# A stencil and adapter kernel on one core: the sum of two stencil terms made by an accumulating transfer instead of by VectorE and TensorE

## The chip, the cores and the metric

One core of a Trainium2 chip. The metric is the device time of one launch in microseconds (us), the median of the runs; the profile is one execution of the same program.

## What is computed

The input x has 32 batches of 512 x 512 numbers in float32. Each batch goes through two layers:

```python
Af = A_grid[None] * f[:, None]
Bf = B_grid[None] * f[:, None]
gradv_Af = _grad(Af[:, 0], 1) + _grad(Af[:, 1], 2)
gradvv_Bf = _grad2(Bf[:, 0], 1) + _grad2(Bf[:, 1], 2) + _grad(_grad(Bf[:, 2], 2), 1) + _grad(_grad(Bf[:, 2], 1), 2)
df = -gradv_Af + gradvv_Bf * 0.5
x = jnp.maximum(f + df * dt[:, None, None], 0.0)
...
hidden = gelu(x @ down_W.T + down_b)
hidden = hidden @ expert_W[idx].T + expert_b[idx] + domain_emb[idx]
x = hidden @ up_W.T + up_b + x
return (x - mu) * jax.lax.rsqrt(var + LN_EPS) * ln_gamma + ln_beta
```

The first layer takes differences along rows and columns of products with fixed grids, with other weights at the edges. The second is an adapter with one expert per batch and a layer norm over the 512 columns.

## The kernel before

**Tiling.** A batch lies in SBUF with four rows (t = 0 to 3) in each of the 128 partitions. The stencil is made in two halves h of 256 columns, so one pass over a half has 128 x 1,024 elements. Each half has five terms: C (the batch times the weights of the point itself), Yp and Ym (neighbours along the columns), U and V (neighbours along the rows). D is the column difference of Z, the product of u (the batch times its dt) with a third grid; it is a part of both row terms, as U + D and V = u_ps - D, since the mixed derivative is a row difference of a column difference.

**Who makes what.** VectorE (`row_terms`, L711): Z from `u_ps` in PSUM (L727) and, in half 0, one further column of Z from `u` in SBUF (L725); U (L734); D (L739 in half 0, L741 in half 1), whose edge column is the sum of a few products (L744, L745, then `edges_done`); the product into `u_ps` (L746); C of half 1 (L749); U + D of the first 128 columns (L755, in place in U); V (L757). After them comes the layer norm of earlier batches: `centre` (L778) at the end of a half, `finish` (L792) between Z and U, which needs `rstd`. A pair is two of the four row groups of a batch; in half h of batch b `finish` serves pair 2b + h - 5, `centre` pair 2b + h - 4.

GpSimd (`products`, L285), once per half: `inverse_deviation` (L315), three tiny operations that end in rstd of the pair 2b + h - 5 (L318, L320, L322); the edge parts (L303, L304); Ym (L307); Yp (L309); in half 0 also C (L312). The last of them counts `y_done`.

TensorE (`stencil`, L518) adds the terms of 128 columns (c = 0 to 3, two for each half) in one bank of PSUM by transposes against a shifted identity: C, the row ghosts, Yp, Ym, U, D, V, four transposes for each term. D has no transposes for c = 0, where U already holds it. It waits for `y_done` and `uv_done` of the half first. Between the halves come the matmuls of the adapter for the batch before (`up`), after them those of this batch (`down`, L577).

ScalarE copies the banks to xT (L449), makes `u` (L360), `u_ps` (L368) and the weights W (L379), the statistics of the layer norm (L423 to L429), xbT (L470) and the gelu hT (L473). SyncE's queue holds the loads of f (1 MB per batch, two batches ahead, after `uv_done` and `y_done` of the batch), the stores of 512 KB and the load of the expert's matrix. GpSimd and its queue issue no transfers.

**Order.** Every engine runs its own list of instructions in order; semaphores tie them. All tiles of the terms (U, V, Yp, Ym, C, D) have one buffer per half, and the next batch's half waits for `x_ready`, TensorE's last transpose of it. The same order holds for all batches but the first two and the last; in batch 2, half 1, the first `finish` stands.

Of the kernel before, what the change touches and what calls it, by code (L numbers as in the profile page):

```python
# [5 lines left out]
def stencil_adapter_kernel(nc, x, dt_b, expert_id, A_grid, B_grid, down_W, down_b, up_W, up_b,  # L6
# [16 lines left out]
    ALU, ACT, AX = mybir.AluOpType, mybir.ActivationFunctionType, mybir.AxisListType  # L23
# [3 lines left out]
    P = 128  # L27
    T = S // P
# [18 lines left out]
    with ctx:  # L47
        def sb(name, shape, dt=fp32):
            return ctx.enter_context(nc.sbuf_tensor(name, shape, dt))
# [4 lines left out]
        def sem(name):  # L54
            return ctx.enter_context(nc.semaphore(name))
# [6 lines left out]
        ident, shift_up, shift_down = wide[:, 2:P + 2], wide[:, 3:P + 3], wide[:, 1:P + 1]  # L62
# [12 lines left out]
        f = sb("f", [P, 2, T, DD])  # L75
        u = sb("u", [P, 2, T, DD])
        one = sb("one", [P, 1])
        U, V, Yp, Ym, C = (sb(n, [P, 2, T, H]) for n in ("U", "V", "Yp", "Ym", "C"))
        Z = sb("Z", [P, T, DD])
        D = sb("D", [P, 2, T, H])  # L80
# [44 lines left out]
        s = {n: sem(n) for n in names.split()}  # L125
        grid_in = {n: sem(f"grid_in_{n}") for n in ("A0", "B0", "A1", "B1", "B2")}
        f_in = [sem(f"f_in{k}") for k in range(2)]
        comb_in = [sem(f"comb_in{k}") for k in range(2)]

        comb_stored = [sem(f"comb_stored{k}") for k in range(R)]  # L130
# [2 lines left out]
        def known(n, least=1):  # L133

            return not isinstance(n, int) or n >= least
# [130 lines left out]
        @block.gpsimd  # L266
        def _(pool):
            pool.memset(wide[:, :], 0.0).then_inc(s["seeded"], 1)
            for tile, value in ((minus_half, -0.5), (one_over_d, 1.0 / DD), (eps, EPS), (one, 1.0)):
                pool.memset(tile[:, :], value).then_inc(s["seeded"], 1)  # L270
            pool.wait_ge(s["seeded"], 1)

            for n, first in enumerate((2, P + 2, 2 - P)):
                if n:
                    pool.wait_ge(s["wide_ready"], n)
                pool.affine_select(out=wide[:, :], in_=wide[:, :], compare_op=ALU.not_equal, fill=1.0,
                                   base=first, pattern=[[-1, P + 4]], channel_multiplier=1).then_inc(s["wide_ready"], 1)

            pool.wait_ge(s["half_ready"], 2)
            pool.tensor_tensor(out=c_c[:, :, :], in0=halfX.rearrange("p a b d -> p (a b) d"), in1=halfY.rearrange("p a b d -> p (a b) d"),  # L280
                               op=ALU.add).then_inc(s["sum_ready"], 1)

            pool.wait_ge(s["coef_ready"], 4)

            def products(b, k, h):  # L285

                J = slice(H * h, H * h + H)
                pool.wait_ge(s["u_ready"], b + 1)
                if known(b):

                    pool.wait_ge(s["x_ready"], (b - 1) * CB + (2 * h + 2))

                q = pair_of(b, k, h, 5)
                if q:
                    inverse_deviation(*q)

                e4, e3 = (slice(0, 4), slice(0, 3)) if h == 0 else (slice(DD - 4, DD), slice(DD - 3, DD))
                if known(b):

                    pool.wait_ge(s["edges_done"], (b - 1) * 2 + (h + 1))  # L300
                elif h == 0:
                    pool.wait_ge(s["edge_ready"], EDGE_OPS)
                pool.tensor_tensor(out=yg_part[:, h, :, :], in0=u[:, k, :, e4], in1=c_yghost[:, h, :, :], op=ALU.mult)  # L303
                pool.tensor_tensor(out=de_part[:, h, :, :], in0=u[:, k, :, e3], in1=c_dedge[:, h, :, :], op=ALU.mult).then_inc(s["edge_parts"], 1)  # L304

                a, lo, n = (1, 0, H - 1) if h == 0 else (0, H - 1, H)
                pool.tensor_tensor(out=Ym[:, h, :, a:a + n], in0=u[:, k, :, lo:lo + n], in1=c_ym[:, :, lo:lo + n], op=ALU.mult)  # L307
                lo, n = (1, H) if h == 0 else (H + 1, H - 1)
                last = pool.tensor_tensor(out=Yp[:, h, :, 0:n], in0=u[:, k, :, lo:lo + n], in1=c_yp[:, :, lo:lo + n], op=ALU.mult)  # L309
                if h == 0:  # L310
                    pool.wait_ge(s["w_ready"], b * 2 + 1)
                    last = pool.tensor_tensor(out=C[:, h, :, :], in0=f[:, k, :, J], in1=W[:, :, :], op=ALU.mult)  # L312
                last.then_inc(s["y_done"], 1)

            def inverse_deviation(q, n):  # L315

                pool.wait_ge(s["squares_done"], q * 2 + 2)
                pool.tensor_tensor(out=var[:, n, :], in0=squares[:, n, :], in1=one_over_d[:, :], op=ALU.mult).then_inc(s["var_done"], 1)  # L318
                pool.wait_ge(s["var_done"], q + 1)
                pool.tensor_tensor(out=var_eps[:, n, :], in0=var[:, n, :], in1=eps[:, :], op=ALU.add).then_inc(s["ve_done"], 1)  # L320
                pool.wait_ge(s["ve_done"], q + 1)
                pool.tensor_tensor(out=rstd[:, n, :], in0=var_eps[:, n, :], in1=minus_half[:, :], op=ALU.pow).then_inc(s["rstd_ready"], 1)  # L322

            def body(b, k):
                for h in range(2):
                    products(b, k, h)

            all_batches(pool, body)
            for q in range(2 * NB - 5, 2 * NB):
                inverse_deviation(q, q % 4)  # L330
# [149 lines left out]
        def _(pe):  # L480
# [37 lines left out]
            def stencil(b, k, h):  # L518

                pe.wait_ge(s["y_done"], b * 2 + (h + 1))  # L520
                pe.wait_ge(s["uv_done"], b * 2 + (h + 1))
                for c in (2 * h, 2 * h + 1):
                    if c >= 2:

# [4 lines left out]
                    bank, cols, loc = x_ps[(c + k) % 2], slice(c * P, c * P + P), slice((c % 2) * P, (c % 2) * P + P)  # L529

                    def add(term, t_out, place=ident, start=False, stop=False):
                        return pe.matmul(bank[:, t_out * P:t_out * P + P], term, place, start=start, stop=stop,  # L532
                                         is_transpose=True, skip_group_check=True)
# [12 lines left out]

                    for t in range(T):
                        add(U[:, h, t, loc], (t - 1) % T, shift_up if t == 0 else ident)
                    if c:
                        for t in range(T):  # L550
                            add(D[:, h, t, loc], (t - 1) % T, shift_up if t == 0 else ident)

                    for t in range(T):
                        last = add(V[:, h, t, loc], (t + 1) % T, shift_down if t == T - 1 else ident, stop=(t == T - 1))
                    last.then_inc(s["x_ready"], 1)
# [36 lines left out]
        def _(dve):  # L592
# [118 lines left out]
            def row_terms(b, k, h):  # L711
# [5 lines left out]
                n = b * 2 + h  # L717
# [31 lines left out]
                    dve.tensor_tensor(out=C[:, h, :, :], in0=f[:, k, :, J], in1=W[:, :, :], op=ALU.mult)  # L749
                dve.wait_ge(s["d_done"], n + 1)  # L750
                dve.wait_ge(s["edges_done"], n + 1)
                if h == 0:

                    dve.wait_ge(s["xp_done"], n + 1)
                    dve.tensor_tensor(out=U[:, h, :, 0:P], in0=U[:, h, :, 0:P], in1=D[:, h, :, 0:P], op=ALU.add)  # L755
                dve.wait_ge(s["xm_done"], n + 1)
                dve.tensor_tensor(out=V[:, h, :, :], in0=u_ps[:, :, :], in1=D[:, h, :, :], op=ALU.subtract).then_inc(s["uv_done"], 1)  # L757

# [83 lines left out]
```

## Time and profile before

| | us |
|---|---|
| median of 3 runs | 749.9 (749.34 to 751.05) |
| span of the profiled execution, first to last instruction | 748.3 |
| TensorE matmul busy in it | 653.9 (87%) |
| VectorE busy | 712.2 (95%) |
| ScalarE busy | 568.2 (76%) |
| GpSimd busy | 517.2 (69%) |
| mean busy share of the DMA engines for SyncE's and ScalarE's queue | 34.2% |

The profiled execution's own device time isn't listed; its span is 1.6 us below the median of the runs. The busy shares are means over the whole span. Start-up, with the grids and the experts' matrices, fills about the first 60 us; from there on the batches follow at an even pace. The start-to-start distance of two instructions of an engine is a better measure than their lengths, as the ends of one and the start of the next overlap by some 0.08 us.

### The profile page before, as it was taken

To read this page: it belongs to the slowest core of one execution; us is meant where nothing else is said; L and a number is where in the kernel's file an instruction comes from. 1 tells how busy PE (TensorE), PEld (TensorE's weight loads), DVE (VectorE), ACT (ScalarE), POOL (GpSimd) and SP (SyncE) were. 2 spreads that over 40 slices of the span, in tenths; PEclk is the share of its full clock that TensorE was granted. 3 is DMA by queue.
4 is the path that set the end of the run, shared out by engine and by line. 5 is a ranking of instruction groups with operands and counts; after the bars stand their busy time and mean duration, and the time that the engine had idled before them with its cause. 6 is when DMAs were issued, how large, how long until landed. Compare 5 with 4: busy or idle time off the path is not lost. (4 is left out here: it accounts for less than half of the span.)

```text
span 748.3 us, 13582 instructions
## 1 busy us (share of the span) xinstructions
PE 653.9 (87%) x4273; PEld 504.2 (67%) x4273; DVE 712.2 (95%) x885; ACT 568.2 (76%) x1069; POOL 517.2 (69%) x493
## 2 busy tenths in 40 slices
PE   2367999999999999999999999999999999999994
PEld 1127777667676776677777776677777766767772
DVE  5967899999999999999999999999999999999975
ACT  3555798777777887777778977777779877777674
POOL 2625777777887777778877777778777777788721
PEclk9988999999999999999999999999999999999998
DMA  7984123323323233233232332232323332323122
GB/s 309 239 267 157 57 99 128 128 74 124 126 98 115 95 126 126 82 114 126 98 122 88 126 126 95 101 126 98 126 88 122 126 108 88 126 110 115 37 119 85
DMA packets 29153, 90.29 MB, mean 121 GB/s; under 512 B 7721, under 2 KB 8272, under 8 KB 24400
## 3 DMA queue, kind: packets, MB, share of 16 engines
q1 hardware_dynamic: 28848, 89.55, 34.2%
q10 hardware_dynamic: 288, 0.52, 0.2%
q8 instruction: 9, 0.15, 0.1%
q14 instruction: 8, 0.07, 0.0%
HBM read 51.74 MB, written 38.31 MB: 120 GB/s over the span
## 5 line engine op out<-in xcount | busy, mean ns | idle before, releaser
L368 ACT ACTIVATE u_ps<-f,dts 128x1024 f32<-128x1024 f32 x64 | 71.5, 1118 | 121.4 <-DVE V L757 121.4
L318 POOL TENSOR_TENSOR var<-squares,one_over_d 128x2 f32<-128x2 f32 x64 | 40.9, 640 | 166.4 <-PE x_ps L532 143.2
L309 POOL TENSOR_TENSOR Yp<-u,c_yp 128x1024 f32<-128x1024 f32 x64 | 153.1, 2391 | 0.0
L307 POOL TENSOR_TENSOR Ym<-u,c_ym 128x1020 f32<-128x1020 f32 x64 | 151.3, 2363 | 0.0
L567 PE MATMUL y_ps<-comb,hT 128*128 128x512 f32 x256 | 131.1, 594 | 0.8 <-ACT hT L473 0.8
L532 PE MATMUL x_ps<-wide,C 128*128 128x128 f32 x512 | 79.4, 277 | 51.0 <-ACT hT L473 47.6
L577 PE MATMUL x_ps<-xT,downT 128*128 128x512 f32 x256 | 115.2, 593 | 0.7 <-ACT xT L449 0.7
L532 PEld LDWEIGHTS x_ps<-wide,C 128*128 128x128 f32 x512 | 60.0, 141 | 75.3 <-ACT hT L473 54.7
L569 PEld LDWEIGHTS y_ps<-wide,xbT 128*128 128x128 f32 x512 | 64.1, 140 | 67.5 <-issue 67.5
L778 DVE SCALAR_TENSOR_TENSOR y_ps<-y_ps,neg_mean,gamma 128x512 f32<-128x512 f32 x128 | 90.2, 751 | 4.0 <-ACT spent L429 3.9
L792 DVE SCALAR_TENSOR_TENSOR g<-y_ps,rstd,beta 128x512 f32<-128x512 f32 x128 | 89.4, 739 | 2.2 <-POOL rstd L322 2.1
L429 ACT ACTIVATE spent<-y_ps,neg_mean 128x512 f32<-128x512 f32 x128 | 86.8, 683 | 2.1
L727 DVE TENSOR_TENSOR Z<-u_ps,c_z 128x1024 f32<-128x1024 f32 x64 | 77.7, 1213 | 6.4 <-ACT u_ps L368 6.4
L449 ACT ACTIVATE xT<-x_ps 128x512 f32<-128x512 f32 x128 | 72.9, 597 | 13.5 <-PE x_ps L532 13.5
L532 PE MATMUL x_ps<-wide,Yp 128*128 128x128 f32 x512 | 81.8, 282 | 0.0
L312 POOL TENSOR_TENSOR C<-f,W 128x1024 f32<-128x1024 f32 x32 | 79.7, 2492 | 0.0
L470 ACT ACTIVATE xbT<-xT,comb 128x512 f32<-128x512 f32 x124 | 78.9, 707 | 0.0
L379 ACT ACTIVATE W<-c_c,one,dts 128x1024 f32<-128x1024 f32 x64 | 78.6, 1228 | 0.0
L746 DVE TENSOR_TENSOR u_ps<-u_ps,c_xm 128x1024 f32<-128x1024 f32 x64 | 78.1, 1221 | 0.0
L757 DVE TENSOR_TENSOR V<-u_ps,D 128x1024 f32<-128x1024 f32 x64 | 77.8, 1216 | 0.0
L577 PEld LDWEIGHTS x_ps<-xT,downT 128*128 128x128 f32 x256 | 46.1, 190 | 46.8 <-issue 45.9
L734 DVE TENSOR_TENSOR U<-u_ps,c_xp 128x1024 f32<-128x1024 f32 x64 | 77.6, 1212 | 0.0
(103 smaller groups left out, 1438.2 us busy)
## 6 DMA issues: line engine op xcount, KB each, us to landing
f<-in_x_dram SPq DMA_DIRECT2D x32, 1024.0 KB, 4.8
out_dram<-g SPq DMA_DIRECT2D x64, 512.0 KB, 2.7
comb<-comb_dram SPq DMA_DIRECT2D x32, 258.0 KB, 2.7
comb_dram<-staged SPq DMA_DIRECT2D x18, 258.0 KB, 2.8
c_xp<-in_L_cond_B_grid_dram SPq DMA_DIRECT2D x1, 1024.0 KB, 4.9
c_xm<-in_L_cond_A_grid_dram SPq DMA_DIRECT2D x1, 1024.0 KB, 6.9
c_yp<-in_L_cond_B_grid_dram SPq DMA_DIRECT2D x1, 1024.0 KB, 9.0
c_ym<-in_L_cond_A_grid_dram SPq DMA_DIRECT2D x1, 1024.0 KB, 11.0
```

The lines of the kernel that those rows point to most:

```text
L307: pool.tensor_tensor(out=Ym[:, h, :, a:a + n], in0=u[:, k, :, lo:lo + n], in1=c_ym[:, :, lo:lo + n], op=ALU.mult)
L309: last = pool.tensor_tensor(out=Yp[:, h, :, 0:n], in0=u[:, k, :, lo:lo + n], in1=c_yp[:, :, lo:lo + n], op=ALU.mult)
L312: last = pool.tensor_tensor(out=C[:, h, :, :], in0=f[:, k, :, J], in1=W[:, :, :], op=ALU.mult)
L379: act.activation(W[:, :, :], c_c[:, :, H * h:H * h + H], ACT.Identity, bias=one[:, :], scale=dts[:, k:k + 1]).then_inc(s["w_ready"], 1)
L429: act.activation(spent[:, j, :], y_ps[2 * (n % 2) + j][:, :], ACT.Square, bias=neg_mean[:, n, j:j + 1], accum_out=squares[:, n, j:j + 1]). ...
L470: act.activation(xbT[:, c, :], xT[:, c, :], ACT.Identity, bias=comb[:, k, DD + c:DD + c + 1]).then_inc(s["xb_ready"], 1)
L532: return pe.matmul(bank[:, t_out * P:t_out * P + P], term, place, start=start, stop=stop, is_transpose=True, skip_group_check=True)
L567: pe.matmul(y_ps[t][:, :], hT[:, t * P:t * P + P], comb[:, k, 0:DD], start=True, stop=False, skip_group_check=True)
L577: last = pe.matmul(x_ps[(CB + k) % 2][:, :], downT[:, c, :], xT[:, c, :], start=(c == 0), stop=(c == CB - 1))
L746: dve.tensor_tensor(out=u_ps[:, :, :], in0=u_ps[:, :, :], in1=c_xm[:, :, J], op=ALU.mult).then_inc(s["xm_done"], 1)
L778: dve.scalar_tensor_tensor(out=y, in0=y, scalar=neg_mean[:, n, j:j + 1], in1=gamma[:, :], op0=ALU.add, op1=ALU.mult).then_inc(s["g_done"], 1)
L792: last = dve.scalar_tensor_tensor(out=g[:, n, j, :], in0=y_ps[2 * (n % 2) + j][:, :], scalar=rstd[:, n, j:j + 1], in1=beta[:, :], op0=ALU. ...
```

## The change

U + D is made for all 256 columns of each half by a transfer from SBUF to SBUF that GpSimd issues and that adds D to what stands in U (512 KB of D for each half). VectorE's sum L755 and the twelve transposes of D per batch go. The transfer is issued behind Yp; ahead of Yp GpSimd now waits for `xp_done` (U), `edges_done` and `d_done` of the same half. TensorE waits for the transfer (`u_summed[h]`) at the start of the half.

```diff
+        u_summed = [sem(f"u_summed{h}") for h in range(2)]
...
                 pool.tensor_tensor(out=Ym[:, h, :, a:a + n], in0=u[:, k, :, lo:lo + n], in1=c_ym[:, :, lo:lo + n], op=ALU.mult)
+
+                pool.wait_ge(s["xp_done"], b * 2 + (h + 1))
+                pool.wait_ge(s["edges_done"], b * 2 + (h + 1))
+                pool.wait_ge(s["d_done"], b * 2 + (h + 1))
                 lo, n = (1, H) if h == 0 else (H + 1, H - 1)
                 last = pool.tensor_tensor(out=Yp[:, h, :, 0:n], in0=u[:, k, :, lo:lo + n], in1=c_yp[:, :, lo:lo + n], op=ALU.mult)
+                pool.dma_start(U[:, h, :, :].rearrange("p t y -> p (t y)"), D[:, h, :, :].rearrange("p t y -> p (t y)"),
+                               accum_op=ALU.add).then_inc(u_summed[h], 16)
                 if h == 0:
...
                 pe.wait_ge(s["uv_done"], b * 2 + (h + 1))
+                pe.wait_ge(u_summed[h], b * 16 + 16)
...
                     for t in range(T):
                         add(U[:, h, t, loc], (t - 1) % T, shift_up if t == 0 else ident)
-                    if c:
-                        for t in range(T):
-                            add(D[:, h, t, loc], (t - 1) % T, shift_up if t == 0 else ident)
-
                     for t in range(T):
                         last = add(V[:, h, t, loc], (t + 1) % T, shift_down if t == T - 1 else ident, stop=(t == T - 1))
...
                 dve.wait_ge(s["edges_done"], n + 1)
-                if h == 0:
-
-                    dve.wait_ge(s["xp_done"], n + 1)
-                    dve.tensor_tensor(out=U[:, h, :, 0:P], in0=U[:, h, :, 0:P], in1=D[:, h, :, 0:P], op=ALU.add)
                 dve.wait_ge(s["xm_done"], n + 1)
```

GpSimd's list before, in the loop over the batches, from Ym of half 0 to Ym of half 1 (in brackets the semaphores that an instruction waits for; the rows without a tile are the registers' arithmetic and the waits):

```order
L307 TENSOR_TENSOR Ym<-u,c_ym 128x4x255
L309 TENSOR_TENSOR Yp<-u,c_yp 128x1024
L311 REGISTER_ALU
L312 TENSOR_TENSOR C<-f,W 128x1024 [waits w_ready]
L291 REGISTER_ALU [waits u_ready]
L317 ISA [waits x_ready]
L318 TENSOR_TENSOR var<-squares,one_over_d 128x2 [waits squares_done]
L319 REGISTER_ALU
L320 TENSOR_TENSOR var_eps<-var,eps 128x2 [waits var_done]
L322 TENSOR_TENSOR rstd<-var_eps,minus_half 128x2 [waits ve_done]
```

The same stretch now. The first large pass behind Ym, Yp, has the new waits, and the transfer stands between Yp and C, ahead of the steps to rstd (the line numbers are 5 to 7 higher):

```order
L308 TENSOR_TENSOR Ym<-u,c_ym 128x4x255
L310 REGISTER_ALU
L314 TENSOR_TENSOR Yp<-u,c_yp 128x1024 [waits d_done,edges_done,xp_done]
L315 DMA U<-D 128x1024
L319 TENSOR_TENSOR C<-f,W 128x1024 [waits w_ready]
L292 REGISTER_ALU [waits u_ready]
L324 ISA [waits x_ready]
L325 TENSOR_TENSOR var<-squares,one_over_d 128x2 [waits squares_done]
L326 REGISTER_ALU
L327 TENSOR_TENSOR var_eps<-var,eps 128x2 [waits var_done]
L329 TENSOR_TENSOR rstd<-var_eps,minus_half 128x2 [waits ve_done]
```

Yp, C, rstd and all that follows them on GpSimd now stand behind the wait for VectorE's edge sum, where before they waited for nothing of this half.

VectorE's list before, half 0, from D to V:

```order
L739 TENSOR_TENSOR D<-Z 128x4x255 [waits z_done]
L744 TENSOR_REDUCE Ym<-yg_part 128x4 [waits edge_parts]
L745 TENSOR_REDUCE D<-de_part 128x4
L746 TENSOR_TENSOR u_ps<-u_ps,c_xm 128x1024
L755 TENSOR_TENSOR U<-U,D 128x4x128 [waits xp_done,edges_done,d_done]
L757 TENSOR_TENSOR V<-u_ps,D 128x1024 [waits xm_done]
```

And now:

```order
L743 TENSOR_TENSOR D<-Z 128x4x255 [waits z_done]
L748 TENSOR_REDUCE Ym<-yg_part 128x4 [waits edge_parts]
L749 TENSOR_REDUCE D<-de_part 128x4
L750 TENSOR_TENSOR u_ps<-u_ps,c_xm 128x1024
L757 TENSOR_TENSOR V<-u_ps,D 128x1024 [waits xm_done,edges_done,d_done]
```

Only the sum in U is gone; V follows the product into u_ps.

## Rows read from the trace of the kernel before

**Rows 1.** Busy us in six stretches of 100 us, from 100 to 700: their sum.
```profile
sum 600.00, PE 554.60 PEld 432.92 DVE 600.00 ACT 480.49 POOL 449.07; mean PE 92.43 PEld 72.15 DVE 100.00 ACT 80.08 POOL 74.84
```

**Rows 2.** Timeline of VectorE: start us, us, engine, line, operation, output<-inputs, count.
```profile
402.04 1.75 DVE L725 TENSOR_TENSOR Z<-u,c_z 128x4 f32<-128x4 f32 x1
...
407.29 2.25 DVE L739 TENSOR_TENSOR D<-Z 128x1020 f32<-128x1020 f32 x1
...
409.54 0.15 DVE L745 TENSOR_REDUCE D<-de_part 128x4 f32<-128x12 f32 x1
409.61 1.22 DVE L746 TENSOR_TENSOR u_ps<-u_ps,c_xm 128x1024 f32<-128x1024 f32 x1
410.74 0.68 DVE L755 TENSOR_TENSOR U<-U,D 128x512 f32<-128x512 f32 x1
411.34 1.21 DVE L757 TENSOR_TENSOR V<-u_ps,D 128x1024 f32<-128x1024 f32 x1
...
414.92 1.40 DVE L792 SCALAR_TENSOR_TENSOR g<-y_ps,rstd,beta 128x512 f32<-128x512 f32 x2
...
417.37 1.21 DVE L741 TENSOR_TENSOR D<-Z 128x1020 f32<-128x1020 f32 x1
...
418.65 1.22 DVE L746 TENSOR_TENSOR u_ps<-u_ps,c_xm 128x1024 f32<-128x1024 f32 x1
...
420.91 1.22 DVE L757 TENSOR_TENSOR V<-u_ps,D 128x1024 f32<-128x1024 f32 x1
...
423.36 1.75 DVE L725 TENSOR_TENSOR Z<-u,c_z 128x4 f32<-128x4 f32 x1
```

**Rows 3.** Timeline of GpSimd (POOL), same columns, idle time before in brackets.
```profile
399.85 0.20 POOL L318 TENSOR_TENSOR var<-squares,one_over_d 128x2 f32<-128x2 f32 x1 [5.03 <-PE x_ps L532]
...
401.05 0.22 POOL L303 TENSOR_TENSOR yg_part<-u,c_yghost 128x16 f32<-128x16 f32 x1
...
401.40 2.37 POOL L307 TENSOR_TENSOR Ym<-u,c_ym 128x1020 f32<-128x1020 f32 x1
403.72 2.39 POOL L309 TENSOR_TENSOR Yp<-u,c_yp 128x1024 f32<-128x1024 f32 x1
406.05 2.41 POOL L312 TENSOR_TENSOR C<-f,W 128x1024 f32<-128x1024 f32 x1
408.40 1.20 POOL L318 TENSOR_TENSOR var<-squares,one_over_d 128x2 f32<-128x2 f32 x1
...
409.94 0.69 POOL L322 TENSOR_TENSOR rstd<-var_eps,minus_half 128x2 f32<-128x2 f32 x1
```

**Rows 4.** Timeline of VectorE early on, the same operation while GpSimd is idle.
```profile
61.42 0.16 DVE L725 TENSOR_TENSOR Z<-u,c_z 128x4 f32<-128x4 f32 x1
```

**Rows 5.** DMA issues: output<-input, queue, count, KB each, median us to landing.
```profile
f<-in_x_dram SPq DMA_DIRECT2D x32, 1024.0 KB, 4.8
out_dram<-g SPq DMA_DIRECT2D x64, 512.0 KB, 2.7
```

**Rows 6.** Timeline of SyncE's queue: the issue of a 1 MB load.
```profile
401.00 0.36 SPq L250 DMA_DIRECT2D f<-in_x_dram  x1
```

**Rows 7.** Timeline of ScalarE (ACT).
```profile
405.88 0.60 ACT L449 ACTIVATE xT<-x_ps 128x512 f32<-128x512 f32 x1
...
408.26 0.60 ACT L449 ACTIVATE xT<-x_ps 128x512 f32<-128x512 f32 x1
412.59 1.12 ACT L368 ACTIVATE u_ps<-f,dts 128x1024 f32<-128x1024 f32 x1 [3.73 <-DVE V L757]
```

**Rows 8.** Timeline of TensorE (PE), matmuls.
```profile
413.73 0.60 PE L532 MATMUL x_ps<-wide,C 128*128 128x128 f32 x4
...
415.22 0.60 PE L532 MATMUL x_ps<-wide,U 128*128 128x128 f32 x4
415.66 0.60 PE L532 MATMUL x_ps<-wide,V 128*128 128x128 f32 x4
417.95 0.66 PE L532 MATMUL x_ps<-wide,C 128*128 128x128 f32 x4 [1.69 <-ACT hT L473]
```

## The prediction

> **What bounds the kernel now.** I read the busy time by stretches first: between 100 and 700 us VectorE is busy all the time, and no other engine is [rows 1]. So the time is VectorE's period for one batch, times the batches. The timeline of VectorE gives that period: the one-column product of Z (L725) starts at 402.04 and again at 423.36, so 21.32 us [rows 2]. In it two instructions are much longer than their work. L725 makes four columns and takes 1.75 us, where an undisturbed one takes 0.16 [rows 4]. D of half 0 (L739) takes 2.25 us, that of half 1 (L741) 1.21, for the same 1,020 elements [rows 2]. The timeline of GpSimd says why: Ym runs from 401.40 to 403.77 and L725 ends at 403.79; C runs from 406.05 to 408.46 and D is done 1.08 after it [rows 2, 3]. In return the tiny product at 408.40 takes 1.20 us and ends as D does, where the one at 399.85 takes 0.20 [rows 3]. So a VectorE operation with two inputs in SBUF and one of GpSimd shut each other out, the later one waits; operations of VectorE with one input in PSUM run beside GpSimd at full speed. GpSimd has room: it stands 5.03 us per batch at the start of half 0 [rows 3], and TensorE waits 1.69 us per batch for hT [rows 8].
>
> **What goes.** The sum for the first 128 columns (L755) takes 0.60 from its start to the next one's, 410.74 to 411.34, on the bounding engine [rows 2]. Three groups of four transposes of D leave TensorE each batch; four of them take 0.44 (V starts 0.44 after U), so 1.3 us [rows 8]. TensorE isn't the bound, so I cost that at nothing for the time: it is only room for a later start.
>
> **What moves, on GpSimd.** Yp is now behind a wait for VectorE's U, D and edge sums of the same half. Before, Yp of half 0 started at 403.72 and GpSimd had C done at 408.46, the scale factor rstd of half 1 at about 410.6; VectorE needed it at 414.92 (L792) [rows 2, 3]. Now Yp starts after the edge sum ends (409.69 on the old clock), and behind it stand, in GpSimd's order, the issue of the transfer, C, the three steps to rstd, the edge parts and Ym of half 1. The old cover of 4 us is gone, and VectorE's L792 of half 1 becomes the one that waits.
>
> The one price that no row has is x, how long GpSimd is held by issuing a transfer. Lower end: 0.36 us, what SyncE's queue spends on a 1 MB load [rows 6]. Upper end: 2.4 us, a full pass over such a tile [rows 3]; writing 128 rows of descriptors shouldn't cost more than touching every element. This transfer reads D, reads U and writes U; three streams at 0.36 each are **1.08**, which I take. The Trainium skill (DMA: Bandwidth & Descriptors, specifications) gives about 1 us to the first byte on GpSimd's path; with 1.0 the period below would be 0.08 less, no run here shows it.
>
> **The new period, step by step.** VectorE without its shut-out times and without L755: 21.32 - (1.75 - 0.16) - (2.25 - 1.21) - 0.60 = **18.09**.
>
> - (a) Wait for rstd in half 1. GpSimd, from the edge sum's end: 0.04 to start, Yp 2.33, x, C 2.35, three steps 1.20 (399.85 to 401.05) = 5.92 + x [rows 3]. VectorE gets to L792 after the product into u_ps (1.13, 409.61 to 410.74) and V, centring and Z (411.34 to 414.92, 3.58), less the 0.08 by which L746 starts ahead of the edge sum's end: 4.63 [rows 2]. The wait is 1.29 + x = **2.37**.
> - (b) C of half 1 (L749, two SBUF inputs) comes 1.13 - 0.08 = 1.05 after the edge sum, while Yp of half 1 runs until 2.42. A shut-out ends some 0.13 before the other's reported end (D: 409.54 - 1.21 = 408.33 against 408.46). So **1.25**, where GpSimd now stands idle.
> - (c) D of half 1 is reached 2.45 after rstd (414.92 to 417.37); Ym of half 1, from 0.35 to 2.72 after it, holds it **0.1**.
> - (d) L725. Call E the end of Yp of half 1. VectorE: C from E-0.13 (1.13, as L746), then V and centring 2.45 (420.91 to 423.36): E+3.45. GpSimd: x, rstd 1.20, edge parts 0.35, so Ym starts at E+2.6 and lets go at E+4.84. Held **1.4**, as today. L739 is no longer held: C is done long before.
>
> Sum 18.09 + 2.37 + 1.25 + 0.1 + 1.4 = **23.2 us**, 1.9 more than now. rstd of a pair is first needed in half 1 of batch 2 (pair 0 is five halves back), so 30 of the 32 batches pay it; 30 x 1.9 = 57. On the profiled execution, span 748.3, this gives 805; the median of the runs lies 1.6 above that span, 749.9, so **807 us**. The first two batches and the tail I leave as they are; a last sum that lands late can add two or three us, and the range takes them.
>
> **Does the sum arrive in time?** The landing L is bounded by the 512 KB store, 2.7 us, and the 1 MB load, 4.8 [rows 5]; a transfer with two reads and a write is nearest to the latter. Where L matters is a loop: a stencil group 2.53 (413.73 to 416.26) [rows 8], ACT's copy, the scaling u, the second copy and u_ps (2.38 + 0.60 + 1.12) [rows 7], then on VectorE Z 1.13 (3.58 - 2.45) and L792 to the edge sum 3.8 (414.92 to 418.73) [rows 2], Yp 2.38 and handovers 0.1: 14.0 + x + L. It binds from L = 8.1 on. So the landing is hidden with 3 us over.
>
> **Rivals.**
> 1. *The transfer lands slowly* (the adding in the DMA engines is slow, or loads share them). For: nothing here shows an adding transfer. Against: the 4.8 us. With L = 14.4, three times that load, the loop is 29.5 us: 30 x 8.2 more, **995 us**. Chance 0.12.
> 2. *The issue holds GpSimd until the data has landed*, x = 4.8: (a) is 6.09, L792 of half 0 then waits 1.3 too (rstd at E+5.95 against E+4.68), (b) 1.25, two short holds 0.2, and L725 gets ahead of Ym: 26.9 us, **917 us**. Chance 0.05.
> 3. *VectorE's C of half 1 also shuts out the writing of descriptors*, which then ends at E+2.16. Ym starts at E+3.7, behind L725, so (d) falls away: 21.8 us, **764 us**. For: the mutual shut-out in rows 2 and 3. The Trainium skill (SBUF — State Buffer, who interferes with whom) speaks against it: such writing needs the write interface, a two-tensor operation takes only the read interface, which it calls inferred; by it the sum stays at 807. Chance 0.07.
> 4. *Not slower.* The shut-outs (b), (c), (d) don't come, since GpSimd starts its passes behind VectorE's two-input operations, and x is 0.36, so (a) is 1.65: 19.7 us, 1.6 less than now, **702 us**. The point from which it decides is 3.23 us of waits in a batch, the difference of 21.32 and 18.09. For: L741 and L749 run free today. Against: they do so only because GpSimd is idle then, and (a) alone takes half of that room. Chance 0.05.
>
> That the change doesn't do what it says (the sum made in the transfer) I see no sign of; it would show in rival 1.
>
> **How the numbers follow.** The forecast has 0.67; 0.04 is left for an order of shut-outs that I haven't drawn. Its own bounds: with x = 0.36, (a) 1.65, sum 22.5, 787 us. Term (d) grows with x as (a) does, up to x = 1.93, where L725 just gets ahead: 24.9, some 857 us; with x = 2.4 (d) is gone, 23.1. Downwards I go to 776 for holds that are shorter than drawn and part of rival 3, upwards to 868 for landings of 9 to 10 us and a longer tail. Left out are most of rivals 1, 2 and 3 and all of 4, about 0.2. Under 0.2% (1.5 us) a measurement of this kernel can't tell from no change. Faster 0.04, within it 0.01, slower 0.95.
>
> **What the changed profile should show.** GpSimd: about 5 us idle before Yp of half 0, released by VectorE's edge sum; the gap from Yp to C is x. VectorE: idle 2 to 3 us before L792 of half 1, released by GpSimd's rstd; C of half 1 some 2.4 us long, L725 still 1.5 or more, D of half 0 down to 1.21. TensorE waits for GpSimd's C or the sum with slack, and VectorE is no longer busy without a gap. It is wrong if L792 doesn't wait, if C of half 1 stays at 1.21, or if TensorE's wait for the transfer is what everything follows.

## The result, and the profile after

The changed kernel takes **801.95 us** (median of 4 runs, 800.71 to 803.59), the kernel before beside it 749.62 (749.05 to 751.05): ratio 1.0697, 95% interval 1.0671 to 1.0722. It is slower by 52.3 us; the prediction was 807. The profiled execution has a span of 801.7 us against 748.3, and 53.4 us over 30 batches are 1.78 us for each.

The busy time from 100 to 700 us, in the columns of [rows 1], here in one piece:

```profile
core 0: us, PE busy (x) PEld busy (x) DVE busy (x) ACT busy (x) POOL busy (x), PEclk, DMA share, GB/s
100.00:700.00 600.00, 510.67 (x3117) 392.78 (x3116) 542.88 (x626) 450.84 (x838) 428.42 (x443) 0.94 0.53 148
```

VectorE was busy for all 600 us and is now for 543, though the kernel is slower: holes have come into the engine that bounds it. Its timeline over one batch, columns as in [rows 2] (the lines are four higher up to L750, and `finish` is still L792):

```profile
404.88 1.44 DVE L729 TENSOR_TENSOR Z<-u,c_z 128x4 f32<-128x4 f32 x1
406.23 1.21 DVE L731 TENSOR_TENSOR Z<-u_ps,c_z 128x1024 f32<-128x1024 f32 x1
...
409.81 1.21 DVE L743 TENSOR_TENSOR D<-Z 128x1020 f32<-128x1020 f32 x1
...
411.09 1.22 DVE L750 TENSOR_TENSOR u_ps<-u_ps,c_xm 128x1024 f32<-128x1024 f32 x1
412.45 1.23 DVE L757 TENSOR_TENSOR V<-u_ps,D 128x1024 f32<-128x1024 f32 x1
...
414.90 1.22 DVE L731 TENSOR_TENSOR Z<-u_ps,c_z 128x1024 f32<-128x1024 f32 x1
418.18 1.41 DVE L792 SCALAR_TENSOR_TENSOR g<-y_ps,rstd,beta 128x512 f32<-128x512 f32 x2 [2.06 <-POOL rstd L329]
...
420.63 1.28 DVE L745 TENSOR_TENSOR D<-Z 128x1020 f32<-128x1020 f32 x1
421.84 0.16 DVE L748 TENSOR_REDUCE Yp<-yg_part 128x4 f32<-128x16 f32 x1
...
423.12 2.53 DVE L753 TENSOR_TENSOR C<-f,W 128x1024 f32<-128x1024 f32 x1
425.57 1.21 DVE L757 TENSOR_TENSOR V<-u_ps,D 128x1024 f32<-128x1024 f32 x1
...
428.02 1.43 DVE L729 TENSOR_TENSOR Z<-u,c_z 128x4 f32<-128x4 f32 x1
```

The period is 428.02 - 404.88 = 23.14 us, where [rows 2] had 21.32 (105.89 to 129.04 and 313.32 to 336.46 give 23.15 and 23.14). D of half 0 is down from 2.25 to 1.21, and L755 is gone. In their place L792 stands idle for 2.06, and C of half 1 (L753), 1.21 before, takes 2.53. GpSimd over the same batch:

```profile
411.31 2.37 POOL L314 TENSOR_TENSOR Yp<-u,c_yp 128x1024 f32<-128x1024 f32 x1 [5.02 <-DVE D L749]
413.61 0.92 POOL L315 DMA_DIRECT2D U<-D  x1
414.26 2.67 POOL L319 TENSOR_TENSOR C<-f,W 128x1024 f32<-128x1024 f32 x1
...
417.43 0.72 POOL L329 TENSOR_TENSOR rstd<-var_eps,minus_half 128x2 f32<-128x2 f32 x1
...
422.20 2.36 POOL L314 TENSOR_TENSOR Yp<-u,c_yp 128x1020 f32<-128x1020 f32 x1 [1.37 <-DVE D L749]
424.50 0.93 POOL L315 DMA_DIRECT2D U<-D  x1
425.15 0.55 POOL L325 TENSOR_TENSOR var<-squares,one_over_d 128x2 f32<-128x2 f32 x1
```

The row that ends VectorE's wait is rstd at 417.43. Followed back from it: C, the transfer's issue, Yp, and in front of Yp 5.02 us of idleness that VectorE's own edge sum ended. Before, about the same idle time (5.03, [rows 3]) lay *behind* all the large passes of a batch, in front of the small steps of the next one, and cost nobody anything. The waits of the whole run, the costliest of VectorE, GpSimd and TensorE (us in total, times, longest):

```profile
POOL Yp L314 <- DVE D L749: 203.8, 64, 18.4
...
PE x_ps L540 <- DMA U<-D: 99.0, 47, 3.7
...
DVE g L792 <- POOL rstd L329: 58.8, 34, 2.4
```

And the DMA issues, columns as in [rows 5]:

```profile
f<-in_x_dram SPq DMA_DIRECT2D x32, 1024.0 KB, 5.3
U<-D POOLq DMA_DIRECT2D x64, 512.0 KB, 4.9
```

### The profile page after: what moved, and what is told of

Read it like the earlier page. It is cut to its first block, busy times and chain, and to the rows that moved or that the text cites. A ratio compares the mean times of both kernels' runs of the same rounds, so it can differ in the third digit from the quotient of the medians.

```text
span 801.7 us, 12960 instructions
## 1 busy us (share of the span) xinstructions
PE 652.2 (81%) x3889; PEld 496.0 (62%) x3889; DVE 696.6 (87%) x853; ACT 576.3 (72%) x1069; POOL 532.2 (66%) x557
## 4 chain that ended last, share of the span: by engine, by line
DVE 30%; PE 21%; issue 16%; DMA 13%; POOL 13%; ACT 3%; SPq 3%; DVEq 1%; POOLq 1%; ACTq 0%
PE x_ps L540 14%; DMA U<-D 10%; DVE g L792 7%; DVE U L738 6%; POOL C L319 5%; DVE D L745 3%; DVE y_ps L778 3%; DVE Z L731 3%; PE x_ps L581 3%; DVE V L757 3%; DVE D L743 3%; POOL U L315 2%; DVE u_ps L750 2%; POOL rstd L329 2%; PE y_ps L571 2%
## 5 line engine op out<-in xcount | busy, mean ns | idle before, releaser
L540 PE MATMUL x_ps<-wide,C 128*128 128x128 f32 x512 | 89.8, 303 | 104.5 <-DMA U<-D 99.0
L540 PEld LDWEIGHTS x_ps<-wide,C 128*128 128x128 f32 x512 | 65.0, 154 | 135.5 <-issue 133.5
L792 DVE SCALAR_TENSOR_TENSOR g<-y_ps,rstd,beta 128x512 f32<-128x512 f32 x128 | 89.8, 742 | 58.9 <-POOL rstd L329 58.8
L456 ACT ACTIVATE xT<-x_ps 128x512 f32<-128x512 f32 x128 | 74.6, 595 | 58.0 <-PE x_ps L540 57.5
L540 PE MATMUL x_ps<-wide,Yp 128*128 128x128 f32 x512 | 89.6, 302 | 0.0
L319 POOL TENSOR_TENSOR C<-f,W 128x1024 f32<-128x1024 f32 x32 | 85.6, 2675 | 0.0
L540 PE MATMUL x_ps<-wide,Ym 128*128 128x128 f32 x512 | 85.0, 292 | 0.0
L540 PE MATMUL x_ps<-wide,U 128*128 128x128 f32 x512 | 84.4, 291 | 0.0
L540 PE MATMUL x_ps<-wide,V 128*128 128x128 f32 x512 | 82.4, 286 | 0.0
L753 DVE TENSOR_TENSOR C<-f,W 128x1024 f32<-128x1024 f32 x32 | 80.7, 2522 | 0.0
```

Of the source, the lines that this page charges most:

```text
L792: last = dve.scalar_tensor_tensor(out=g[:, n, j, :], in0=y_ps[2 * (n % 2) + j][:, :], scalar=rstd[:, n, j:j + 1], in1=beta[:, :], op0=ALU. ...
```

## The experiments

The theory on record: GpSimd's Yp, behind a wait for VectorE's edge sum, delays rstd and makes large passes of the two engines meet; the issue adds to that; the landing is hidden. The rivals are the landing, an issue that holds GpSimd for long, and a shut-out between C and the issue. Ratios are to the kernel before on the same chip.

### Cutting the change in its parts

**e1_waits_only** is the kernel before with the three waits alone:

```diff
                 pool.tensor_tensor(out=Ym[:, h, :, a:a + n], in0=u[:, k, :, lo:lo + n], in1=c_ym[:, :, lo:lo + n], op=ALU.mult)
+
+                pool.wait_ge(s["xp_done"], b * 2 + (h + 1))
+                pool.wait_ge(s["edges_done"], b * 2 + (h + 1))
+                pool.wait_ge(s["d_done"], b * 2 + (h + 1))
```

> The kernel before with nothing changed but the three waits ahead of GpSimd's Yp; no transfer, the sum L755 and the transposes of D stay. My theory (the cost is GpSimd's late Yp: VectorE's two-input operations meet it, and rstd comes late): VectorE's period is the floor 18.09, plus the sum 0.60 which now meets Yp of half 0 (1.25), plus C of half 1 behind Yp (1.3), plus L725 behind Ym (1.3): 22.5 to 22.8 us, so 785 to 795 us. L792 of half 1 hardly waits here, since the sum's hold covers it. Rival (the transfer is the cost: its issue, its landing, its traffic): about 750 us, as before.

Measured: 791.58 us, ratio 1.0543 (1.0511 to 1.0575), so 41.8 us slower with no transfer at all, inside the expected 785 to 795. Its VectorE timeline:

```profile
400.55 1.43 DVE L729 TENSOR_TENSOR Z<-u,c_z 128x4 f32<-128x4 f32 x1
...
407.89 1.99 DVE L759 TENSOR_TENSOR U<-U,D 128x512 f32<-128x512 f32 x1
409.80 1.21 DVE L761 TENSOR_TENSOR V<-u_ps,D 128x1024 f32<-128x1024 f32 x1
...
418.26 2.52 DVE L753 TENSOR_TENSOR C<-f,W 128x1024 f32<-128x1024 f32 x1
...
423.15 1.42 DVE L729 TENSOR_TENSOR Z<-u,c_z 128x4 f32<-128x4 f32 x1
```

Each operation of VectorE with two inputs in SBUF that comes soon after the edge sum now runs into Yp: the sum in U is 1.31 longer in start-to-start time (1.91 against 0.60), C 1.31. D of half 0 gives 1.04 back and the one-column product 0.32. 1.31 + 1.31 - 1.04 - 0.32 = 1.26, and the period is 22.60, 1.28 above that of before. The waits alone cost more than the transfer does (next run).

**e2_no_transfer** is the changed kernel without the transfer and TensorE's wait for it. D is left out of the upper row term.

```diff
-                pool.dma_start(U[:, h, :, :].rearrange("p t y -> p (t y)"), D[:, h, :, :].rearrange("p t y -> p (t y)"),
-                               accum_op=ALU.add).then_inc(u_summed[h], 16)
...
-                pe.wait_ge(u_summed[h], b * 16 + 16)
```

> The changed kernel without the transfer and without TensorE's wait for it; D is left out of the upper row term, so this part of the computation is missing. The waits ahead of Yp stay. My theory: only the 0.9 us for which the issue holds GpSimd goes, from the wait of L792 (2.1 to about 1.2); C of half 1 and L725 are held as in the changed kernel. Period 23.1 - 0.9 = 22.2 us, so about 774 us. Rival (landing and TensorE's waits for it set the pace): 750 us or less, since the landing of 4.9 us and 1.3 us of transposes are gone.

Measured: 774.11 us, ratio 1.0316 (1.0288 to 1.0343), period 22.17, as expected. L792's counterpart waits 1.10 instead of 2.06:

```profile
404.22 1.41 DVE L789 SCALAR_TENSOR_TENSOR g<-y_ps,rstd,beta 128x512 f32<-128x512 f32 x2 [1.10 <-POOL rstd L327]
...
409.16 2.52 DVE L750 TENSOR_TENSOR C<-f,W 128x1024 f32<-128x1024 f32 x1
...
414.06 1.43 DVE L726 TENSOR_TENSOR Z<-u,c_z 128x4 f32<-128x4 f32 x1
```

C and the one-column product are as long as in the changed kernel, so the transfer acts in one place alone, the wait for rstd, by 0.96 us. The prediction had counted the issue in term (d), the hold of the one-column product, as well. GpSimd right behind Yp of half 1 shows why it isn't there, first in e2, then in the changed kernel, where the issue runs from 424.50 to 425.15:

```profile
410.56 1.18 POOL L323 TENSOR_TENSOR var<-squares,one_over_d 128x2 f32<-128x2 f32 x1
411.82 0.20 POOL L325 TENSOR_TENSOR var_eps<-var,eps 128x2 f32<-128x2 f32 x1
```

```profile
425.15 0.55 POOL L325 TENSOR_TENSOR var<-squares,one_over_d 128x2 f32<-128x2 f32 x1
425.78 0.20 POOL L327 TENSOR_TENSOR var_eps<-var,eps 128x2 f32<-128x2 f32 x1
```

Without the issue the first tiny product meets VectorE's C and is held until C is done, 1.18 us instead of 0.20. With the issue it starts 0.65 later and is held until the same point. The second tiny product comes 1.26 us after Yp in e2 and 1.28 after it in the changed kernel: in half 1 the issue lies under VectorE's C.

The account of the change: the waits +41.8, the sum and the transposes taken away -17.5 (791.58 to 774.11), the transfer +27.8 (774.11 to 801.95), which is 0.93 us for each of 30 batches. The parts belong to this order of taking them: the sum taken away ends its own hold of 1.31, but uncovers the wait for rstd.

**e6_two_issues** adds to the changed kernel a second, plain transfer of 512 KB behind each:

```diff
+                if known(b) or h:
+                    pool.wait_ge(spare_in, (b * 2 + h) * 16)
...
+                pool.dma_start(spare[:, :], c_ym[:, 0:2, :].rearrange("p t y -> p (t y)")).then_inc(spare_in, 16)
```

> The changed kernel with a second transfer of 512 KB issued behind the first each time, a plain copy of a constant tile to a spare one, awaited by nobody but the next such issue. My theory: the issue's hold of 0.65 to 0.9 us counts twice, in the wait of L792 of half 1 and in L725's hold behind Ym: period 23.14 + 1.3 to 1.8, so 840 to 855 us. Rival (issuing is free, only the landing or the adding counts): 800 to 810 us. Should L725 get ahead of Ym instead, its hold of 1.3 goes and the period is about 22.6, 785 us.

Measured: 848.89 us, ratio 1.1282 (1.1213 to 1.1351). GpSimd, then VectorE:

```profile
415.71 0.93 POOL L318 DMA_DIRECT2D U<-D  x1
416.35 0.87 POOL L320 DMA_DIRECT2D spare<-c_ym  x1
416.92 2.66 POOL L323 TENSOR_TENSOR C<-f,W 128x1024 f32<-128x1024 f32 x1
```

```profile
406.20 2.13 DVE L733 TENSOR_TENSOR Z<-u,c_z 128x4 f32<-128x4 f32 x1
...
420.84 1.41 DVE L796 SCALAR_TENSOR_TENSOR g<-y_ps,rstd,beta 128x512 f32<-128x512 f32 x2 [2.71 <-POOL rstd L333]
```

One more issue moves what follows it by 0.57 us, the wait for rstd by 0.65 (2.71 against 2.06), and holds the one-column product 0.69 longer in this batch, 0.54 in most others (1.98 against 1.44). The time is inside the expected 840 to 855: this added issue is paid twice, in (a) and in (d), as VectorE's C covers no more than the first one. The first is paid once, in (a), by e2.

### Is the landing hidden?

**e11_late_wait** moves TensorE's wait for the transfer from the start of the half to just ahead of the first transposes of U, with V put before U:

```diff
                 pe.wait_ge(s["uv_done"], b * 2 + (h + 1))
-                pe.wait_ge(u_summed[h], b * 16 + 16)
...
                     for t in range(T):
-                        add(U[:, h, t, loc], (t - 1) % T, shift_up if t == 0 else ident)
+                        add(V[:, h, t, loc], (t + 1) % T, shift_down if t == T - 1 else ident)
+                    if c == 2 * h:
+                        pe.wait_ge(u_summed[h], b * 16 + 16)
                     for t in range(T):
-                        last = add(V[:, h, t, loc], (t + 1) % T, shift_down if t == T - 1 else ident, stop=(t == T - 1))
+                        last = add(U[:, h, t, loc], (t - 1) % T, shift_up if t == 0 else ident, stop=(t == T - 1))
```

> The changed kernel with nothing but that later wait of TensorE and U behind V. My theory (in the changed kernel the landing is hidden, TensorE's waits of 2 us per half cost nothing): 797 to 804 us, no change. Rival (TensorE's 99 us of waits for the transfer are part of the loss): 780 us or less.

Measured: 807.24 us, ratio 1.073 (1.0709 to 1.0752); the period is 23.15. TensorE's wait for the transfer, 99.0 us in all before, is nearly gone, and nothing is won:

```profile
PE x_ps L539 <- POOL C L319: 38.5, 28, 1.6
PEld x_ps L539 <- DMA U<-D: 14.9, 33, 0.7
```

So in the changed kernel the landing is under cover, and the rival (780 us or less) falls. The result is 3 us above my range of 797 to 804. The intervals of the two ratios just overlap, and the traces show where a difference can come from. In the changed kernel a wait for the landing sometimes makes TensorE itself late: at 628.41 it comes out of a wait of 2.56 us with four transposes at 1.11 us instead of 0.60, and GpSimd's small product at 635.04 waits 1.20 us for it. Ym then comes late, and the one-column product slips ahead of it: it is 0.15 to 0.18 long in 5 batches and 1.43 to 1.45 in 22. In two more Ym is only a little late and holds it for longer (2.02 and 2.27). GpSimd waits for TensorE at that place in just these seven batches. In e11 all 29 in the loop take 1.44 or more. The 28 batches from 105.89 to 749.70 take 643.81 us in the changed kernel, those from 108.64 to 756.67 in e11 648.03, 4.2 more; the spans of the two executions differ by 3.7.

**e3_c_behind_v** takes away two of the four terms of the loss in the changed kernel, (b) and (d), by an order of VectorE's list in which C of half 1 comes after V:

```diff
-                if h == 1:
-                    dve.wait_ge(s["w_ready"], b * 2 + 2)
-                    dve.tensor_tensor(out=C[:, h, :, :], in0=f[:, k, :, J], in1=W[:, :, :], op=ALU.mult)
...
-                dve.tensor_tensor(out=V[:, h, :, :], in0=u_ps[:, :, :], in1=D[:, h, :, :], op=ALU.subtract).then_inc(s["uv_done"], 1)
+                v_made = dve.tensor_tensor(out=V[:, h, :, :], in0=u_ps[:, :, :], in1=D[:, h, :, :], op=ALU.subtract)
+                if h == 1:
+                    dve.wait_ge(s["w_ready"], b * 2 + 2)
+                    v_made = dve.tensor_tensor(out=C[:, h, :, :], in0=f[:, k, :, J], in1=W[:, :, :], op=ALU.mult)
+                v_made.then_inc(s["uv_done"], 1)
```

> The changed kernel with VectorE's C of half 1 behind V instead of ahead of it; the same work, the transfer stays. My theory (mutual shut-out, a matter of which instructions meet): C then starts when Yp of half 1 is done, so its hold of 1.3 us goes; VectorE reaches L725 1.3 us earlier, ahead of Ym of half 0, so that hold of 1.3 goes too, against 0.2 for V behind the product it reads. Period 20.6 to 20.9, about 730 to 740 us, below the kernel before. L792 of half 1 still waits 2.1 us. Rival (VectorE is slowed by the transfers' traffic, or the landing sets the pace): 795 us or more. If the landing loop (14.0 + 0.9 + 4.9 = 19.8) is longer than I think, the period stays near 21.

Measured: 776.07 us, ratio 1.0352 (1.0321 to 1.0383). The two holds are gone (C 1.22, the one-column product 0.16), but only 26 us came of it, a miss of some 40. TensorE's timeline shows what is next:

```profile
410.61 0.60 PE L573 MATMUL y_ps<-wide,xbT 128*128 128x128 f32 x4
414.62 1.11 PE L540 MATMUL x_ps<-wide,C 128*128 128x128 f32 x4 [3.41 <-DMA U<-D]
...
417.55 1.06 PE L540 MATMUL x_ps<-wide,U 128*128 128x128 f32 x4
...
421.08 0.60 PE L540 MATMUL x_ps<-wide,Ym 128*128 128x128 f32 x4
```

It waits 3.41 us for the transfer, and four transposes that take 0.60 before the wait take 1.06 behind it, until about 421; the mean granted clock is 0.93 from 100 to 700 us. From 414.62 to 421.08 it needs 6.46 us for what takes it 3.42 in the other half (403.72 to 407.14). So this wait costs its length and then, at the lower of TensorE's two levels (1.2 instead of 2.4 GHz), 3.0 us more. VectorE waits in turn, for ScalarE's u_ps:

```profile
424.23 1.22 DVE L731 TENSOR_TENSOR Z<-u_ps,c_z 128x1024 f32<-128x1024 f32 x1 [4.03 <-ACT u_ps L375]
```

This comes in every second batch, and the periods alternate between 21.7 and 22.7 us, 22.2 on average. The 21.7 in the next expectation is the shorter of the two.

**e8_c_behind_v_unawaited** tells whether that was the landing. It is e3 with a transfer of the same kind and size into a spare tile, which nobody waits for in that half. D is left out of the upper row term.

```diff
-                pool.dma_start(U[:, h, :, :].rearrange("p t y -> p (t y)"), D[:, h, :, :].rearrange("p t y -> p (t y)"),
-                               accum_op=ALU.add).then_inc(u_summed[h], 16)
+                pool.dma_start(spare[:, :], c_ym[:, 0:2, :].rearrange("p t y -> p (t y)"),
+                               accum_op=ALU.add).then_inc(spare_in, 16)
...
-                pe.wait_ge(u_summed[h], b * 16 + 16)
```

> The run with C behind V once more, but the transfer adds a constant tile to a spare tile and TensorE doesn't wait for it; issue, bytes and adding stay, D is left out of the upper row term. Theory (in that run the landing loop, with TensorE's clock falling in its wait, was what kept the period at 21.7): now 18.1 + 0.5 (V behind its product, twice) + 2.1 (L792) = 20.8 us, about 735 us. Rival (traffic or the adding slows the engines): it stays at 776 us.

Measured: 740.04 us, ratio 0.9829 (0.9782 to 0.9876), period 20.81. The issue, the traffic and the order are those of e3, and 36 us are gone (39 by the ratios; I had expected 41): they were the wait for the landing, with the clock behind it.

**e10_c_behind_v_late_wait** is e3 with the late wait of e11, the edits of those two diffs together.

> The run with C behind V and the real transfer, with TensorE's wait for the sum moved from the head of the half to just ahead of the transposes of U, and these behind those of V. Theory (there the landing bound, and TensorE waited 3.4 us and then ran slowly): 1.9 us of transposes now run in the landing, the wait falls to 1.5 us or less, the clock holds, and VectorE's sum of terms sets the period, 20.8 to 21.0 us: 738 to 745 us, faster than the kernel before. Rival (the transfer costs by other means, its traffic on ScalarE's input f or its adding): 765 us or more.

Measured: **740.19 us**, ratio 0.9843 (0.9822 to 0.9865), the best complete kernel here, 1.6% under the kernel before, 62 us under the changed one and inside the expected range. TensorE still waits, later and shorter (1.62 us, where I had said 1.5 or less), and its transposes stay at 0.60; the mean granted clock from 100 to 700 us is 1.00:

```profile
401.17 0.66 PE L539 MATMUL x_ps<-wide,U 128*128 128x128 f32 x4 [1.62 <-DMA U<-D]
401.66 0.60 PE L539 MATMUL x_ps<-wide,C 128*128 128x128 f32 x4
```

VectorE's period is 20.81 (401.75 to 422.56); what is left in it is above all the wait for rstd:

```profile
401.75 1.21 DVE L744 TENSOR_TENSOR D<-Z 128x1020 f32<-128x1020 f32 x1
...
410.14 1.41 DVE L794 SCALAR_TENSOR_TENSOR g<-y_ps,rstd,beta 128x512 f32<-128x512 f32 x2 [1.59 <-POOL rstd L329]
...
418.90 0.16 DVE L730 TENSOR_TENSOR Z<-u,c_z 128x4 f32<-128x4 f32 x1
...
422.56 1.21 DVE L744 TENSOR_TENSOR D<-Z 128x1020 f32<-128x1020 f32 x1
```

Two orders that each gained less or nothing alone (e3 26 us, e11 none) gain 62 together, since each takes away what bounded the other.

**e7_before_c_behind_v** gives the kernel before the same order of V and C, by the diff of e3 (its sum in U stays where it was), to see how much of that gain is the order's.

> A control: the kernel before, no transfer, with VectorE's C of half 1 behind V. My theory (C of half 1 is held only where Yp of half 1 is late): nothing is gained, since it isn't held there; V waits 0.2 us behind the product that it reads, and the mutual holds may fall worse: 755 to 782 us. Rival (C behind V is better whatever GpSimd does, so the gain of 26 us in the changed kernel says nothing on holds): 740 us or less.

Measured: 746.37 us, ratio 0.993 (0.9907 to 0.9952): 0.7% of the 1.6%. I had expected a loss and had a rival for a large gain; it is neither. The one-column product slips ahead of Ym (0.16 long), but D of half 0 stays held (2.33, 2.25 before) and the sum in U now takes 1.57 instead of 0.68: the meeting with GpSimd moves on to the next operation with two inputs in SBUF.

### Moving the transfer instead

**e5_after_yp** puts the waits and the transfer behind Yp; a tiny product carries the waits:

```diff
-                pool.wait_ge(s["xp_done"], b * 2 + (h + 1))
...
                 last = pool.tensor_tensor(out=Yp[:, h, :, 0:n], in0=u[:, k, :, lo:lo + n], in1=c_yp[:, :, lo:lo + n], op=ALU.mult)
+                pool.wait_ge(s["xp_done"], b * 2 + (h + 1))
...
+                pool.tensor_tensor(out=mark[:, :], in0=eps[:, :], in1=eps[:, :], op=ALU.mult)
                 pool.dma_start(U[:, h, :, :].rearrange("p t y -> p (t y)"), D[:, h, :, :].rearrange("p t y -> p (t y)"),
```

> The changed kernel with Yp ahead of the waits (a tiny product carries them), the transfer and C of half 0 behind. My theory: L792 hardly waits (GpSimd 0.04 + 0.4 + 0.65 + 2.6 + 1.2 = 4.9 us from the edge sum, VectorE 4.9), C of half 1 and L725 are still held in part; but the sum of half 1 is issued 3 us after its edge sum, so the landing loop (stencil group, ScalarE, VectorE, landing 4.9), which the run with C behind V showed to bind, is near 22. Period 21.3 to 22.3, 750 to 780 us. Rival (only the waits' place counts, the landing is hidden): under 745 us.

Measured: 775.35 us, ratio 1.0298 (1.0249 to 1.0348). It is inside the expected range, and what was expected to bind does. The wait for rstd is down to 0.21, while C of half 1 takes 2.10 and D of half 0 2.31 again; then TensorE waits 4.36 us for the landing (until 421.11), with transposes at 1.06 behind it, and VectorE 2.63 for u_ps (until 430.42). Every second batch has such a wait. **e4_after_c** puts them behind C, the last large pass:

```diff
                 if h == 0:
...
+                pool.wait_ge(s["xp_done"], b * 2 + (h + 1))
...
+                pool.tensor_tensor(out=mark[:, :], in0=eps[:, :], in1=eps[:, :], op=ALU.mult)
+                pool.dma_start(U[:, h, :, :].rearrange("p t y -> p (t y)"), D[:, h, :, :].rearrange("p t y -> p (t y)"),
+                               accum_op=ALU.add).then_inc(u_summed[h], 16)
```

> The changed kernel with Yp and C made as early as in the kernel before and the waits, with a tiny product that carries them, and the transfer behind them. My theory: L792 doesn't wait and C of half 1 isn't held; D of half 0 is held again by C (1.04) and L725 by Ym (1.3 to 1.6): 18.09 + 0.2 + 1.04 + 1.5 = 20.8 to 21.0, so 735 to 745 us: the transfer then pays for itself. Rival (the transfer costs what it costs wherever it is issued): 795 us or more.

Measured: 771.43 us, ratio 1.0281 (1.0248 to 1.0315), 26 us or more above what I expected. TensorE waits 2.55 us for the landing and then runs at the lower level; it is behind, ScalarE's u_ps is late, and VectorE waits 1.36 for that. **e9_after_c_unawaited** is e4 with the spare transfer of e8 in place of the sum (D is left out of the upper row term):

> The run with the waits and the transfer behind C once more, with the transfer to a spare tile, not awaited by TensorE; D is left out of the upper row term. Theory (landing loop and TensorE's clock): 20.8 to 21.0 us, 738 to 745 us, as I had expected of the run with the real transfer. Rival: it stays at 771 us.

Measured: 754.72 us, ratio 1.0035 (1.0012 to 1.0058). So 17 us of e4's time are the landing's. The expectation (738 to 745) missed by 10 us. Two of the three holds in these rows I had counted in e4's sum, the third I had not:

```profile
407.81 1.48 DVE L734 TENSOR_TENSOR Z<-u,c_z 128x4 f32<-128x4 f32 x1
...
412.80 2.22 DVE L748 TENSOR_TENSOR D<-Z 128x1020 f32<-128x1020 f32 x1
...
422.47 1.69 DVE L750 TENSOR_TENSOR D<-Z 128x1020 f32<-128x1020 f32 x1
```

All three meet a GpSimd pass here. The last one, D of half 1, meets Yp of half 1, which met nothing in the kernel before; that is 0.48 us in each batch (1.69 against 1.21). GpSimd has five large passes of some 2.35 us in a batch of 21.1, and VectorE three large operations with two inputs in SBUF; an order that frees one pair made another meet, in this run as in e7.

## Why the prediction was right, and where its terms were off

The main mechanism held: late rstd and the shut-outs behind the new wait (e1), plus the issue (e2, e6), with the landing under cover (e11). One step of it, the issue in term (d), did not, and came out by luck. The terms, each as start-to-start time in the batch shown above:

| term | predicted | measured | from |
|---|---|---|---|
| floor | 18.09 | 18.09 | what is left of the period |
| (a) wait for rstd, half 1 | 2.37 | 2.15 | 418.18 - 414.90 - 1.13 |
| (b) C of half 1 held | 1.25 | 1.32 | 425.57 - 423.12 - 1.13 |
| (c) D of half 1 held | 0.1 | 0.08 | 421.84 - 420.63 - 1.13 |
| (d) one-column product held | 1.4 | 1.27 | 406.23 - 404.88 - 0.08 |
| V behind L750 | none | 0.23 | 412.45 - 411.09 - 1.13 |
| period | 23.2 | 23.14 | |

- **The issue x** was sized at 1.08. The next instruction starts 0.65 after it (413.61 to 414.26), and C's row is then 2.67 long instead of 2.41: 0.91 together, by e2 0.93 to 0.96 in the time. The 1.08 came out of three streams at SyncE's 0.36 each; nothing shows that the streams are what it counts. GpSimd's whole way from the edge sum's end to rstd is 6.95 us (411.17 to 418.12) against 7.00 in the prediction, since small steps that came out longer made up for it.
- **The issue in (d)** is the step that failed. The prediction has x ahead of Ym in this term too. By e2 it isn't there: without the issue, GpSimd's tiny product is held by VectorE's C for as long. Yp's end to Ym is 2.60 us (424.50 to 427.10) against 2.63 predicted, only because the hold that the prediction left out is about as long as the x that it put in. It is also not of one mind here: it lets (d) grow with x, but its 22.5 us for x = 0.36 and its 0.08 for x = 1.0 change (a) alone. By its own sum they would be 21.8 and 0.16.
- **A delay was missing.** L755 had also stood between the product into u_ps and V, which reads it. Without it V starts 1.36 after that product instead of 1.13. It costs nothing here: it lies ahead of L792, whose wait is shorter by as much. That is why (a) came out small; with this 0.23 it is 2.38 against 2.37.
- **Even batches.** I took 30 equal ones. In five of them (d) doesn't come, since TensorE is late, and in two it is longer (see e11): 636.42 to 704.62 are three batches of 22.7. Against equal batches that is 4 us less, most of the 5 us between 807 and 801.95.
- **The landing**, taken as 4.8 from the load of twice the size [rows 5], has a median of 4.9 (4.5 to 9.0). It is hidden, as said, in most batches; in the seven uneven ones it reaches GpSimd through TensorE's lower level. "3 us over" was a margin in a chain that I had drawn at the full clock. In e3, with the same landing, TensorE's wait and its lower level made that chain the bound. The loop of 14.0 + 0.9 + 4.9 = 19.8 us left out the 3.0 us that TensorE loses behind its wait; with them it is 22.8, near the longer of e3's two periods.
- **Rival 1** (slow landing) and **rival 2** (issue holds until landed) fall by the rows of the changed kernel: the landing is 4.9 and GpSimd goes on after 0.65. **Rival 4** falls with all four terms there, 4.82 us of waits against its limit of 3.23.
- **Rival 3** (C of half 1 shuts out the issue): the issue of half 1 at 424.50 has C beside it, which then really runs until 425.57, and the next instruction starts 0.65 later, as in half 0, where no such operation stands beside it (413.61 to 414.26). This row agrees with what the Trainium skill says (SBUF — State Buffer, who interferes with whom), that descriptor writing needs the write interface and a two-tensor operation takes the read interface only, there called inferred. In e9, C starts 0.49 into the issue of half 1 (403.74), and the next instruction comes 1.08 after it, at 404.82. That one had something else to wait for, ScalarE's last sum of squares, which ends 0.08 before:

```profile
404.54 0.20 ACT L442 ACTIVATION_READ_ACCUMULATOR spent<-y_ps,neg_mean 128x1 f32 x1
```

- The Trainium skill (DMA: Bandwidth & Descriptors, specifications) gives about 1 us to the first byte on GpSimd's path. That is another quantity than the 0.9 us that GpSimd itself loses here; when the first byte moved, no row here shows.

## What to carry to other kernels

Cost an edit that moves work to a DMA queue by the waits that its issue needs: they sit in the order of the issuing engine, and everything behind them inherits them. Here the waits alone cost 42 us and the transfer, by its issue, 28; the work taken away gave only 17 back. Where two engines shut each other out, removing a meeting moves it to the next pair, so draw both timelines for the whole period before counting a gain; and put the consumer's wait for the transfer directly ahead of the first instruction that needs it, with the order on the other engines set for it, and judge the two edits together.

## What the runs showed of the hardware

- A transfer SBUF to SBUF that adds 512 KB lands in 4.9 us (median; 4.5 to 9.0), where a store of 512 KB takes 2.7. The loads of f go from 4.8 to 5.3 in the changed kernel, to 6.4 or 6.5 in e3, e5, e8 and e10 and to 6.8 with a second transfer (e6), but stay at 4.8 in e4 and e9.
- An issue of GpSimd shows 0.92 us in its row, while the next instruction starts after 0.65 and, as a large pass, is 0.26 longer than else.
- TensorE's lower level follows waits of 2.55 us (e4, 403.53), 3.41 us (e3) and 4.36 us (e5), with transposes at 1.06 instead of 0.60. Behind the 2.09 us of the changed kernel at 406.51 and the 1.62 us of e10 it isn't seen (0.65 and 0.66). The length of the wait alone doesn't tell: in the changed kernel it follows 2.55 us at 167.24 and not 2.55 us at 144.15 or 2.73 us at 121.15.
- Beside a large pass of the other engine, even a tiny operation with two inputs in SBUF is held to the end of that pass, on either side: VectorE's one-column product (0.16 alone, 1.44 beside Ym) and GpSimd's 128x2 product (0.20 alone, 1.18 beside C in e2).
- On VectorE V, which waits for and reads the result of the product just ahead of it, starts 1.36 us after that product, where an instruction that doesn't starts 1.13 after it.
